# First-phase norms issued behind the first head's projections, the gate folded into Wo by two engines, a third aoT buffer

## What was changed

In the first phase TensorE issues `norms(c - 1)` behind `qk_first(c, 0)` and waits for each pair of hT's column blocks by itself; ScalarE and GpSimd take the layernorm's `rstd` after the second head's work. In the fold, GpSimd multiplies Wo by the gate into a small buffer (`wf`), VectorE turns the mean row into `mg` in one operation and then writes Wo, so that a tile's output needs one VectorE operation in place of two multiplications and two additions on two engines (`tmp` is gone). The fold's uses are given an earlier end. ao's two loads are separate steps, aoT has three buffers, tiles from 22 on are loaded three ahead, tile 24's loads stand before those of w2, and 12 of the `up` groups move ahead of tile 24's projection. `down` of the first block goes over its inner dimension in three parts.

```diff
@@ -118,11 +118,15 @@
     def back(n, *steps):
         return list(steps) if t >= n else []
+    n = 3 if t >= NT - 10 else 2
     yield use([[("wo", t, 0, kt)] for kt in range(KT)],
               [("wo_out", t, 0)] + more(1, ("xg", t + 1))
               + back(1, ("norm2", t - 1), ("h2_store", t - 1)) + more(2, ("x_load", t + 2)))
     yield use([[("wo", t, 1, kt)] for kt in range(KT)],
-              [("wo_out", t, 1)] + more(2, ("ao_load", t + 2)) + [("x1_store", t)]
+              [("wo_out", t, 1)] + more(n, ("aoT_load", t + n), ("aoR_load", t + n))
+              + [("x1_store", t)]
               + more(1, ("ao_stats", t + 1)) + [("x1_stats", t)])
@@ -130,7 +134,8 @@
 TILE_IT = 26 * NT + 13
 AT = {0: [("mod2_load", 0)], 24 * NT: [("wo_load",)],
-      26 * NT + 2: [("ao_load", 0), ("ao_load", 1), ("x_load", 0), ("x_load", 1), ("xg", 0)],
+      26 * NT + 2: [("aoR_load", 0), ("aoT_load", 0), ("aoR_load", 1), ("aoT_load", 1),
+                   ("x_load", 0), ("x_load", 1), ("xg", 0)],
       TILE_IT - 2: [("ao_stats", 0)],
       30 * NT + 8: [("h2_load", 0)], 30 * NT + 20: [("h2_mod", 0)]}
 for _n in range(16):
@@ -207,7 +212,7 @@
         elif g == 24 * NT:
             fill.give(bound_uses(7), 2 * FOLD_IT)
         elif g == FOLD_IT:
-            fill.give(fold_uses(), 2 * TILE_IT - 8)
+            fill.give(fold_uses(), 2 * TILE_IT - 30)
         elif g >= TILE_IT and (g - TILE_IT) % 8 == 0 and g < NG - 8:
             fill.give(tile_uses(tiles.pop(0)), 2 * g + 16)
         border = pos < 4 and g >= 4
@@ -224,15 +229,20 @@
             fill.half(2 * g + 1, border and pos in (1, 2), 1 if border and pos in (0, 2) else 0)
     fill.rest()
     steps.append(("att_end",))
-    steps += [("w2_load", 0), ("w2_load", 1)]
+    steps += [("aoT_load", NT - 8), ("aoR_load", NT - 8), ("w2_load", 0), ("w2_load", 1)]
     mt = 0
     for t in tiles:
+        if t == NT - 8:
+            steps += [("up", 0, n) for n in range(mt, mt + 4)]
+            mt += 4
         for _, atoms, after in tile_uses(t):
             for a in atoms:
                 steps.extend(a)
             steps.extend(after)
-            steps.append(("up", 0, mt))
-            mt += 1
+            n_up = 1 if t >= NT - 8 else 2
+            steps += [("up", 0, n) for n in range(mt, mt + n_up)]
+            mt += n_up
     steps += [("w2_load", 2), ("norm2", NT - 1), ("h2_store", NT - 1), ("w2_load", 3)]
     steps += [("up", 0, n) for n in range(mt, MT)]
     return steps
@@ -325,9 +335,10 @@
     ga_b = at("ga_b", H, F32, STG)
     gabo = at("gabo", H, F32, STG + 4096)
     xo = [at("xo%d" % i, H, F32, RW + 16384 + 4096 * i) for i in range(3)]
-    tmp = [at("tmp%d" % i, 512, F32, RW + 28672 + 2048 * i) for i in range(2)]
+    wf = [at("wf%d" % i, 512, F32, RW + 28672 + 2048 * i) for i in range(2)]
+    mg = at("mg", 512, F32, RW + 16384 + 8192)
     aoR = [at("aoR%d" % i, H, BF16, SL[2] + 2048 * i) for i in range(2)]
-    aoT = [at("aoT%d" % i, H, BF16, SL[2] + 4096 + 2048 * i) for i in range(2)]
+    aoT = [at("aoT%d" % i, H, BF16, o) for i, o in enumerate((SL[2] + 4096, SL[2] + 6144, SQ))]
     h2 = [at("h2_%d" % i, H, BF16, STG + 8192 + 2048 * i) for i in range(3)]
     h2F = [at("h2F%d" % i, KT * CW, BF16, o) for i, o in enumerate((SL[2] + 8192, EX))]
     x1f = [at("x1f%d" % i, H, F32, o) for i, o in enumerate(
@@ -442,12 +454,14 @@
     last_proj = ("proj", 7, NC - 1, 1)
     def wait_x1(e, t):
-        e.wait_ge(g_x1, t + 1)
-        e.wait_ge(v_x1, t + 1)
-
-    def wait_hT(e, c):
-        e.wait_ge(v_hT, c + 1)
-        e.wait_ge(a_hT, 3 * c + 3)
+        e.wait_ge(*emptied(("wo", t, 1)))
+    def wait_hT(e, c, kt):
+        if kt < 2:
+            e.wait_ge(v_hT, c + 1)
+        else:
+            e.wait_ge(a_hT, 3 * c + kt // 2)
     def wait_h(e, t):
         c, i = t // 4, t % 4
@@ -545,8 +559,8 @@
                 if n >= 2:
                     pe.wait_ge(a_qk1, n - 1)
                 pe.wait_ge(d_wa, 32)
-                wait_hT(pe, c)
                 for kt in range(KT):
+                    wait_hT(pe, c, kt)
                     i = mm(bank(b), W01[w][:, kt * 256 + h * 128:kt * 256 + (h + 1) * 128],
                            hT[:, kt * S + c * CW:kt * S + (c + 1) * CW], kt == 0, kt == KT - 1)
                 i.then_inc(p_qk1, 1)
@@ -574,9 +588,9 @@
                        silu_T[:, kt:kt + 1], kt == 0, kt == KT - 1)
         i.then_inc(p_start, 1)
         for c in range(NC):
+            qk_first(c, 0)
             if c >= 1:
                 norms(c - 1)
-            qk_first(c, 0)
             if c + 1 < NC:
                 transposes(c + 1)
             qk_first(c, 1)
@@ -619,18 +633,23 @@
             i.then_inc(p_u, 1)
         def down(b):
-            for i in range(4):
-                for ch in range(2):
-                    n = 2 * (4 * b + i) + ch
-                    if n >= 4:
-                        pe.wait_ge(v_y, n - 3)
-                    for kt in range(MT):
-                        pe.wait_ge(a_u, MT * b + kt + 1)
-                        pe.wait_ge(d_w2[kt // 8], 16)
-                        ins = mm(bank(3 + n % 4), g_sb[kt][:, i * 128:(i + 1) * 128],
-                                 w2q[kt // 8][:, kt % 8 * H + ch * 512:kt % 8 * H + (ch + 1) * 512],
-                                 kt == 0, kt == MT - 1)
-                    ins.then_inc(p_y, 1)
+            parts = ((0, 16), (16, 24), (24, MT)) if b == 0 else ((0, MT),)
+            for four in range(2):
+                for k0, k1 in parts:
+                    for i4 in range(4):
+                        n = 8 * b + 4 * four + i4
+                        i, ch = (n // 2) % 4, n % 2
+                        if k0 == 0 and n >= 4:
+                            pe.wait_ge(v_y, n - 3)
+                        for kt in range(k0, k1):
+                            pe.wait_ge(a_u, MT * b + kt + 1)
+                            pe.wait_ge(d_w2[kt // 8], 16)
+                            ins = mm(bank(3 + n % 4), g_sb[kt][:, i * 128:(i + 1) * 128],
+                                     w2q[kt // 8][:, kt % 8 * H + ch * 512:kt % 8 * H + (ch + 1) * 512],
+                                     kt == 0, kt == MT - 1)
+                        if k1 == MT:
+                            ins.then_inc(p_y, 1)
         for step in steps:
             kind = step[0]
@@ -727,10 +746,9 @@
                 b = uses[key][1]
                 if kt == 0:
                     wait_bank(pe, key)
-                    pe.wait_ge(d_at[t % 2], 16 * (t // 2 + 1))
-                    s, n = emptied(("wo_fold", 1, 1))
-                    pe.wait_ge(s, n)
-                i = mm(bank(b), aoT[t % 2][:, kt * 128:(kt + 1) * 128],
+                    pe.wait_ge(d_at[t % 3], 16 * (t // 3 + 1))
+                    pe.wait_ge(v_wo, 2 * KT)
+                i = mm(bank(b), aoT[t % 3][:, kt * 128:(kt + 1) * 128],
                        Wo_sb[:, kt * H + ch * 512:kt * H + (ch + 1) * 512], kt == 0, kt == KT - 1)
                 if kt == KT - 1:
                     i.then_inc(p_use, 1)
@@ -802,10 +820,9 @@
             qk_out(c, 0)
             if c + 1 < NC:
                 hT_out(c + 1)
+            qk_out(c, 1)
             if c + 2 < NC:
                 rstd(c + 2)
-            qk_out(c, 1)
-            if c + 2 < NC:
                 norm(c + 2)
         def bound_ln(h):
@@ -1088,10 +1105,13 @@
                     ts(ga_b[:, cs], ga_b[:, cs], OUT_SCALE, None, ALU.mult).then_inc(v_ga, 1)
                 else:
                     w = Wo_sb[:, kt * H + ch * 512:kt * H + (ch + 1) * 512]
-                    ins = stt(w, w, vecT[:, C_LNW + kt:C_LNW + kt + 1], bank(7), ALU.mult,
-                              ALU.subtract)
-                    if kt == KT - 1:
-                        ins.then_inc(v_use, 1)
+                    if kt == 0:
+                        ve.wait_ge(v_ga, ch + 1)
+                        tt(mg[:, :], bank(7), ga_b[:, cs], ALU.mult).then_inc(v_use, 1)
+                        ve.wait_ge(*emptied(key))
+                    ve.wait_ge(g_wf, KT * ch + kt + 1)
+                    stt(w, wf[kt % 2][:, :], vecT[:, C_LNW + kt:C_LNW + kt + 1], mg[:, :],
+                        ALU.mult, ALU.subtract).then_inc(v_wo, 1)
             elif kind == "ao_stats":
                 t = step[1]
                 ve.wait_ge(d_ar[t % 2], 16 * (t // 2 + 1))
@@ -1106,15 +1126,9 @@
                 cs = slice(ch * 512, (ch + 1) * 512)
                 wait_use(ve, key)
                 ve.wait_ge(g_rB, t + 1)
-                ve.wait_ge(v_ga, 2)
-                if t >= 1 and ch == 0:
-                    ve.wait_ge(g_x1, t)
-                stt(tmp[ch][:, :], bank(uses[key][1]), rsB[t % 4][:, 0:1], ga_b[:, cs], ALU.mult,
-                    ALU.mult).then_inc(v_use, 1)
-                if ch == 1:
-                    ve.wait_ge(*emptied(key))
-                    ve.wait_ge(g_xg, t + 1)
```

(51 more changed lines are left out.)

## The program it belongs to

```python
mod = (silu(c) @ wmod).reshape(6, H)              # sa, ca, ga, sb, cb, gb
ga, gb = (sign * max(abs, 0.25) of each)
h = layernorm(x) * (1 + ca) + sa
q, k, v = h @ Wq + bq, h @ Wk + bk, h @ Wv + bv   # 8 heads
attn = softmax(q k^T / sqrt(128))
ao = attn @ v1 - lam * (attn @ v2)                # v1, v2: halves of the heads' v
ao = 0.2 * (layernorm(ao) * ln_w + ln_b)
x = x + ga * (ao @ Wo + bo)
h = layernorm(x) * (1 + cb) + sb
out = x + gb * (gelu(h @ w1 + b1) @ w2 + b2)
```

## Where the time went without the edit

| | us |
|---|---|
| time, median of the runs | 2413.58 (fastest 2413.3) |
| the profiled execution's own time | 2408.82 |
| its span on the slowest core (core 7) | 2407.3 |
| TensorE (PE) busy | 2289.0 (95%) |
| ScalarE (ACT) busy | 1367.2 |
| VectorE (DVE) busy | 691.0 |
| GpSimd (POOL) busy | 319.6 |

### Its profile

One profiled execution on the slowest core, in us unless ns is written; L12 is line 12 of the kernel. 1 busy time (PEld: TensorE's weight loads), 2 busy tenths in 40 slices (PEclk: granted clock), 3 DMA queues, 4 the chain that ended last, 5 costly groups with the idle time before them and its releaser, 6 DMA issues.

```text
span 2407.3 us, 43330 instructions; the slowest of 8 cores (2393.0 to 2407.3 us)
## 1 busy us (share of the span) xinstructions
PE 2289.0 (95%) x16852; PEld 1283.9 (53%) x16852; DVE 691.0 (29%) x1210; ACT 1367.2 (57%) x1413; POOL 319.6 (13%) x317
## 2 busy tenths in 40 slices
PE   2799999999999999999999998899999999999999
PEld 1345666666665666666656664344444444444444
DVE  2752222222221222212255665831212021111101
ACT  1644999999988999999977773203030212212030
POOL 1321000000000000000035444520101010100100
PEclk8899999999999999999999999999999999999999
DMA  9614123134329000003275678651202020211101
GB/s 178 233 36 71 28 41 42 32 57 63 58 32 122 11 6 10 10 6 62 76 222 174 171 193 227 193 174 36 67 22 88 18 70 19 69 35 53 53 18 44
DMA packets 165430, 187.91 MB, mean 78 GB/s; under 512 B 104608, under 2 KB 129260, under 8 KB 164720
## 3 DMA queue, kind: packets, MB, share of 16 engines
q1 hardware_dynamic: 146640, 148.97, 21.4%
q0 software_dynamic: 18448, 35.65, 10.9%
q10 hardware_dynamic: 144, 0.52, 0.1%
HBM read 153.66 MB, written 67.12 MB: 92 GB/s over the span
## 4 chain that ended last, share of the span: by engine, by line
PE 87%; DVE 4%; issue 3%; DMA 3%; ACT 2%; POOL 1%; SPq 1%; DVEq 0%; ACTq 0%; POOLq 0%
PE bk L502 45%; PE sc L502 41%; DMA wm<-wmod 2%; ACT expT L754 1%; DMA aoT<-ao_scr 1%; DVE bst L981 1%; DVE bst L982 1%; DVE Wo_sb L866 0%; DMA xr<-x 0%; PE sc L524 0%; DVE tmp L866 0%; ACT hT L754 0%; SPq L1353 0%; POOL rsC L1252 0%; DVE h2F L863 0%
## 5 line engine op out<-in xcount | busy, mean ns | idle before, releaser
L754 ACT ACTIVATE expT<-sc,Bneg 128x1024 bf16<-128x1024 f32 x1024 | 1109.1, 1115 | 146.2 <-PE sc L502 137.0
L502 PEld LDWEIGHTS bk<-v_aug,expT 128*128 128x128 bf16 x8192 | 543.0, 98 | 239.1 <-issue 30.9
L502 PE MATMUL bk<-v_aug,expT 128*128 128x129 bf16 x8192 | 630.7, 221 | 13.6 <-DVE ao_ch L858 8.7
L502 PE MATMUL sc<-qS,kS 128*128 128x512 bf16 x2048 | 611.2, 380 | 12.1 <-ACT expT L754 7.6
L754 ACT ACTIVATE g<-sc,vecT 128x512 bf16<-128x512 f32 x256 | 176.5, 689 | 703.0 <-PE sc L502 703.0
L502 PE MATMUL sc<-h2F,w_sb 128*128 128x512 bf16 x2048 | 446.6, 379 | 0.0
L502 PE MATMUL bk<-w2q,g 128*128 128x512 bf16 x1536 | 334.1, 379 | 0.0
L502 PEld LDWEIGHTS sc<-h2F,w_sb 128*128 128x128 bf16 x2048 | 200.5, 98 | 242.1 <-issue 0.8
L502 PE MATMUL bk<-hT,Wre 128*128 128x512 bf16 x768 | 284.0, 380 | 1.3 <-DVE tg L1058 0.8
L502 PEld LDWEIGHTS bk<-w2q,g 128*128 128x128 bf16 x1536 | 150.2, 98 | 181.3
L502 PEld LDWEIGHTS sc<-qS,kS 128*128 128x128 bf16 x2048 | 174.9, 98 | 102.8 <-issue 33.2
(11 more groups left out here) (117 smaller groups left out, 1222.3 us busy)
## 6 DMA issues: line engine op xcount, KB each, us to landing
xr<-x SPq DMA_DIRECT2D x32, 512.0 KB, 6.7
xo<-x SPq DMA_DIRECT2D x32, 512.0 KB, 4.4
x_scr<-xo SPq DMA_DIRECT2D x32, 512.0 KB, 4.5
x1f<-x_scr SPq DMA_DIRECT2D x32, 512.0 KB, 4.0
out<-x1f SPq DMA_DIRECT2D x32, 512.0 KB, 2.9
wms<-wmod POOLq DMA_DIRECT2D x8, 1024.0 KB, 12.6
ao_scr<-ao_ch SPq DMA_DIRECT2D x32, 256.0 KB, 3.1
w1b<-w POOLq DMA_DIRECT2D x8, 1024.0 KB, 20.5
```

Source lines behind the costliest of these rows:

```text
L502: return tensor.matmul(out, lhsT, rhs, start=start, stop=stop, skip_group_check=True)
L754: return scalar.activation(out, in_, fn, bias=bias, scale=scale)
```

## On the chip

The kernel needs nearly the same time, 0.45% less.

The changed kernel's median over 19 executions was 2409.6 us (lowest 2390.67), beside 2412.69 us for the kernel before (lowest 2408.41). The ratio is 0.9955, 95% interval 0.9937 to 0.9972: the gain is clear of the noise and about half of the forecast. A later set of runs gave the same kernel 0.9935 (0.9921 to 0.9949), 2392.8 against 2408.3 us as undisturbed medians. The first set has something that the later one does not show.

A forecast was written before the change was run, and what follows sets the result against it. TensorE, busy for 95% of the span, was the bound, so only its gaps and lower-clock stretches could be won: 6 (first phase) + 3 (fold) + 13 (tail) + 1 (attention tiles) = 23 us, from 2413.5 to 2390 us, range 2375 to 2407.

The forecast's parts named there:

- The tail: Behind the last exp: TensorE waited 17.2 us, 15.8 for aoT; earlier loads, up groups and less VectorE work win 13 us.
- the fear that fuller DMA queues would give part back: In the tail: DMA, busy for 0.78, must move the same bytes in less time, so the wait may return.
- The fold: Gate into Wo: bank 7, waited for 4.5 us, is free after one VectorE operation; GpSimd sets the pace; 3 us won.
- the other side: VectorE misses a segment border by 5 us or more, DMA queues give the tail's wait back: about 2418 us.
- 6 + 1 us won: Two terms of the sum: 6 us in the first phase, 1 us in the 22 tiles inside attention.
- The first phase: Ahead of the first head's projections: norms behind them hide TensorE's 9.7 us wait for GpSimd's squares; 6 us won.
- The feed-forward: From 1570 us on: hardly a gap, so it stays as it was.

## Review

### Why the prediction was wrong

It forecast 23 us less, about 1%, and a time of 2390 us in a range of 2375 to 2407. Measured was a ratio of 0.9955, about 11 us, and a median of 2409.6 us. The gain comes from the tail, the projections of the last ten tiles behind the last exp, which took 17.5 us less as the median of the cores. Two things kept the rest away. The fold of the gate into Wo, which was to give 3 us, took 3.7: that is the step of the prediction that failed, and with smaller differences at both ends a core at the usual clock gained 13.7 us. And in 5 of 13 undisturbed executions of the first set of runs two neighbouring cores were some 20 us behind the rest and set the time (in the traced one they ran at 0.81 of the clock through the first phase); the other eight have a median of 2394.1 us, about 18 us below the kernel before and inside the range. The prediction had no term for that, and what brings it is open.

- **The tail: right in mechanism, short in size.** It was put at 13 of 17 us idle and gave 17.5 (112.2 to 94.7 us from the last exp to the first matmul on w2). TensorE's wait for the transposed rows went from 15.8 us to none, and the fear that fuller DMA queues would give part back was not borne out there: DMA was busy for 0.86 of 1475 to 1570 us on core 7, and no matmul waited for it. What was left out is the clock: around that wait the granted clock stood at 0.5, that is 1.2 GHz, for 10 to 14 us on every core before, and in the changed kernel's tail it never fell. On core 7 the stage lost 15.2 us of idle time and 2.3 of busy time. VectorE's other work shrank too: its second normalization took 1.45 us on average before and 0.81 after, beside the addition of 1.55 us that fell away; what that was worth by itself, and what each of the tail's edits was, no run separates.
- **The fold: wrong in sign, and the step that failed.** The prediction took the early release of PSUM bank 7 as the term of its sum (3 us), and left the chance that VectorE, paced by GpSimd, comes late to a segment's border to its sentence on the other side. Both happened. From exp 768 to 832 a core gained 4.0 us. But GpSimd's eight multiplications and VectorE's writes made 12.3 us for the second half of Wo; it began at iteration 829, so VectorE reached the division of the segment that ends at 832 late, TensorE waited 7.5 us in one piece, the granted clock stood at 0.5 (1.2 GHz) for 7 to 10 us around the end of that wait, and exp 832 to 880 took 7.7 us more. With the fold ended eight iterations earlier, that stretch took 64.0 us in place of 71.4 and the longest wait for the division 0.9 us: the loss at the border is one of place. The earlier stretch then took 72.4 us in place of 67.7, since the step between the two halves waits for the first. Both stretches together took 135.4 us before the change, 139.1 with it and 136.4 with the earlier end, so the 3 us of the sum were not there in any place tried. The place was in the diff: in the kernel before, the second half came behind that border, and the earlier end put it three iterations of 1.1 us ahead of it, where 12 us reach across.
- **The other side's price.** For a missed border and a tail that gives nothing back the prediction named about 2418 us and did not add it up: 5 us lost and 6 + 1 us won on 2413.5 make about 2411.5.
- **The first phase: about half of its size, and not by the wait that was booked.** It was put at 6 of the 9.7 us that TensorE waited for GpSimd's squares. All of the 9.7 us went, but the wait moved on: TensorE's idle time from 60 us to the first exp was 15.6 us before and 17.5 after, as medians of the cores (after: the six at the usual clock). The gain is one of the clock, for which no term stood: over the same stretch TensorE's busy time fell from 136.3 to 131.3 us, with the granted clock at 0.5 for 20.5 us before and 13.1 after. The first exp came 3.5 us earlier (212.0 to 208.5); with the first phase put back as it was and the rest as changed, it came at 212.7 us, and that kernel was at 0.9950 of the time before. With the first phase as the only change the kernel was at 0.9978, about 5 us. The wait for ScalarE's normalized rows rose from 20.5 to 27.8 us and that for VectorE's combined Wv from 2.2 to 5.5: the prediction had named both as close behind and took too little off for them.
- **The feed-forward: not unchanged.** It was said to stay and took 3.6 us more. In its first block TensorE waited up to 4.9 us for VectorE, whose inputs are loaded behind the tail's last stores. The two cores that waited 0.3 us or not at all took 834.0 and 833.6 us for the feed-forward, as before, and the others 836.5 to 839.1. Which of those loads would have to move was not tried.
- **The clock of the slowest core: not foreseen.** In 5 of the first set's 13 undisturbed executions two neighbouring cores were some 20 us behind the rest at a mean clock near 0.98, and the kernel took 2408 to 2412 us. The traced one shows a granted clock of 0.81 for some 150 us on both cores and a first exp at 229.3 us in place of 208.5. The kernel before never took over 2417.15 us in its 16 undisturbed executions there, and none of 23 executions with the new first phase showed such a pair in the later sets, which ran on two chips. Whether the denser first phase, the chip or the hour set it off in the first set is open; the first phase as the only change, in a later set, did not.

### What to carry to other kernels

A wait that ends is worth what is left when the next thing in line is late: list the runners-up of each wait and their times before booking it. A long wait can also cost the clock of the work around it (2.3 us on core 7 in this tail). When work is handed to a slower engine and another, in-order engine follows at its pace, count the length of the whole hand-over in iterations and look for the next deadline within that length; freeing the resource in between does not help with it. A time set by the slowest of eight cores needs the cores' own spans beside it, or a clock event on two of them hides part of a gain that all of them have: here 11 us remained of about 18.

### What the runs showed of the hardware

- A granted clock of 0.81 on two neighbouring cores, from 73 to 233 us on both but for 6.8 us at 0.5, while the other six were at 1.00 but for short falls to 0.5, with TensorE as busy (30.00 and 29.97 of 30 us from 120 us on, on cores 1 and 7). The Trainium skill ("TensorE: Matmul & The Clock Gate", Seeing it yourself) describes a peak-current limiter that takes a whole die to 13/16 of the clock, 0.81, and holds it while the load lasts. The value agrees; the extent does not: cores 2 and 3 of the same die never were at 0.81, and from 1570 us on core 1's mean clock was 1.00 with TensorE busy for 833.39 of 837 us.
- VectorE's write of Wo with both tensors in SBUF took 0.74 us or, next to a GpSimd multiplication, up to 1.57, and GpSimd's multiplication 1.15 us or, next to a VectorE write, up to 1.55; the old fold, which read the mean from PSUM with GpSimd idle, took 0.74 in all 16. The Trainium skill ("SBUF — State Buffer", Who interferes with whom) says that a VectorE instruction with two SBUF inputs contends with a GpSimd instruction that reads SBUF. The traces agree: two of each make a round of 3.35 us. In the same way the tail's additions of two SBUF tensors before the change took 1.55 us on average, on core 7 0.69 with GpSimd idle and up to 1.93 beside its addition of the gated bias (gabo); the new operation, which reads PSUM and one SBUF tensor, took 0.75. Two SBUF inputs are not the whole of it: the second normalization, which reads one large tensor from SBUF, took 0.81 us with GpSimd idle and 1.61 in eight of the ten cases in which a GpSimd addition ran beside it.
